# Spreading the adaLN modulation of two layers over the stages that follow it

### What is the reference?

```python
mod = (_silu(L0_c) @ L0_wmod).reshape(L0_c.shape[0], 6, 1, -1)      # wmod: 256 x 1536
sa, ca, ga, sb, cb, gb = (mod[:, 0], mod[:, 1], mod[:, 2], mod[:, 3], mod[:, 4], mod[:, 5])
ga = (2 * (ga >= 0) - 1) * jnp.maximum(jnp.abs(ga), 0.25)            # gb likewise
h = _layernorm(x, axis=-1) * (1 + ca) + sa
x = x + ga * mamba(h)                                                # layer 1: channel attention
h = _layernorm(x, axis=-1) * (1 + cb) + sb
x = x + gb * experts(h)                                              # 8 experts, top 2
```

### What does the change do?

`setup` is gone. Its work is in the Mamba stage and in routing:

- SyncE loads `cT`, batch 0's x, then layer 0's `wmod`, and then the weights. Both layers' `wmod`, rows and signs live in buffers of the scan (`su`, `delta`), their products in the PSUM of the scan.
- TensorE computes layer 0's columns first of all, and its rows at place 51 of batch 0; VectorE finishes the rows at place 55.
- Layer 1's `wmod` is loaded when `su[0]` is free after batch 6, and its columns and rows are computed behind batch 7's output products.
- The copies to `s_h0` are issued four per period in the first two scan periods; those to `s_h1` in layer 0's routing, after the clearing of the spare rows, which is there too.

```diff
-def setup(nc, io, keep):
...
+        wmod = [su[1 - ly][:, 0:3 * KD, :].rearrange("p a b -> p (a b)").rearrange("p (k n) -> p k n", k=KD) for ly in range(2)]
+        row = [delta[1 - ly][0:B, 0:3, :].rearrange("p a b -> p (a b)") for ly in range(2)]
+        rowp = [wp[0:B, 0, :], wp[0:B, 1, :], yacc[0:B, 0, :]]
+        colp = yacc[:, 1, 0:2 * KD * B].rearrange("p (c b) -> p c b", b=B)
...
         def _(sp):
+            for ly in range(2):
+                sp.dma_start(cT[:, ly], io["cT"][ly]).then_inc(c_in.sem, 16)
             sp.dma_start(x[:, :, :], one(x_dram, 0)).then_inc(x_in.sem, 16)
+            sp.dma_start(wmod[0], io["wmod"][0].rearrange("(k p) n -> p k n", p=P)).then_inc(wmod_in.sem, 16)
+            sp.dma_start(keep["ident"][:, :], io["ident"]).then_inc(ident_in.sem, 16)
...
-            for ly in range(2):
-                for b in range(B):
-                    sp.dma_start(io[f"h{ly}"][b * L:(b + 1) * L, 1, :], io["modrow"][ly][b:b + 1, 3 * D:].to_broadcast([L, D])).then_inc(gates_out.sem, 16)
+            sp.dma_start(keep["below"][:, :], io["below"]).then_inc(consts.sem, 16)
+            sp.dma_start(keep["iota"][:, :], io["iota"]).then_inc(consts.sem, 16)
...
+            def store_row(ly):
+                sp.wait_ge(row_ok.sem, row_ok.at(ly))
+                sp.dma_start(io["modrow"][ly], row[ly][:, 2 * D:]).then_inc(row_out.sem, 16)
...
+            def load_wmod1(b, par):
+                if isinstance(b, int) and b == B - 2:
+                    sp.wait_ge(t_mm.sem, t_mm.at(b, 2))
+                    sp.dma_start(wmod[1], io["wmod"][1].rearrange("(k p) n -> p k n", p=P)).then_inc(wmod_in.sem, 16)
+
+            def copy_gate(n):
+                def step(b, par):
+                    if not isinstance(b, int) or b >= 2:
+                        return
+                    if not before(b) and n == 0:
+                        sp.wait_ge(row_out.sem, row_out.at(0))
+                    rows = 4 * b + n
+                    sp.dma_start(io["h0"][rows * L:(rows + 1) * L, 1, :], io["modrow"][0][rows:rows + 1, 3 * D:].to_broadcast([L, D])).then_inc(gates_out.sem, 16)
+                return step
...
-            periods(sp, [(0, load_x), (57, store_bc), (101, load_tail), (116, store_x1), (127, store_h2)], unit)
+            periods(sp, [(0, load_x), (57, store_bc), (60, store_row0)] + [(67 + 8 * n, copy_gate(n)) for n in range(4)] + [ (101, load_tail), (107, load_wmod1), (116, store_x1), (127, store_h2)], unit)
             sp.wait_ge(x1_out.sem, 16 * B)
             sp.wait_ge(h2_out.sem, 16 * B)
             sp.wait_ge(gates_out.sem, gates_out.at(0))
+            sp.wait_ge(consts.sem, consts.at(0))
+            store_row(1)
+            sp.wait_ge(row_out.sem, row_out.at(1))
...
         def _(act):
+            act.wait_ge(c_in.sem, c_in.at(1))
+            nc.scalar.activation(sT[:, :, :, :], cT[:, :, :, :], ACT.Silu).then_inc(silu_c.sem, 1)
...
-                          (82, gated(0)), (98, gated(1)), (107, residual(0)), (109, residual(1)),
-                          (111, norm_x1), (113, offset_x1), (127, logits)], unit)
+                          (82, gated(0)), (98, gated(1)), (107, residual(0)), (109, residual(1)),
+                          (111, norm_x1), (113, offset_x1), (116, modulation1), (127, logits)], unit)
...
         def _(pe):
+            def rows(ly):
+                for n in range(3):
+                    for k in range(KD):
+                        mm_ = nc.tensor.matmul(rowp[n], sT[:, ly, k, :], wmod[ly][:, k, n * 512:(n + 1) * 512], start=(k == 0), stop=(k == KD - 1))
+                mm_.then_inc(row_mm.sem, 1)
+
+            def modulation1(b, par):
+                if isinstance(b, int) and b == B - 1:
+                    pe.wait_ge(wmod_in.sem, wmod_in.at(1))
+                    pe.wait_ge(h_ok.sem, h_ok.at(b))
+                    pe.wait_ge(z_ok.sem, z_ok.at(b))
+                    columns(1)
+                    rows(1)
...
+            pe.wait_ge(silu_c.sem, 1)
+            pe.wait_ge(wmod_in.sem, wmod_in.at(0))
+            columns(0)
             pe.wait_ge(ready.sem, 5 + MD)
...
-            periods(pe, events + [(100, out(0)), (102, out(1)), (104, out(2)), (105, out(3)), (120, turn2), (123, logits)], unit)
+            periods(pe, events + [(51, rows0), (100, out(0)), (102, out(1)), (104, out(2)), (105, out(3)), (107, modulation1), (120, turn2), (123, logits)], unit)
...
 def route(nc, io, keep, ly):
...
+        @block.sync
+        def _(sp):
+            if ly == 0:
+                sp.wait_ge(spare_ok.sem, 1)
+                for name in ("x1", "out"):
+                    sp.dma_start(io[name][T:].rearrange("(p s) d -> p (s d)", s=SPARE), spare[:, :]).then_inc(spare_out.sem, 16)
+                sp.dma_start(io["wtab"][0:1], spare[0:1, 0:1]).then_inc(spare_out.sem, 16)
+                sp.wait_ge(spare_out.sem, spare_out.at(0))
+                for b in range(B):
+                    sp.dma_start(io["h1"][b * L:(b + 1) * L, 1, :], io["modrow"][1][b:b + 1, 3 * D:].to_broadcast([L, D])).then_inc(gates_out.sem, 16)
+                sp.wait_ge(gates_out.sem, gates_out.at(0))
```

More of the change, by code:

```diff
@@ L235, in mamba @@
         hT2 = r.sb("hT2", [P, KD, L])
+        cT = r.sb("cT", [P, 2, KD, B])
+        sT = r.sb("sT", [P, 2, KD, B])
+        wmod = [su[1 - ly][:, 0:3 * KD, :].rearrange("p a b -> p (a b)").rearrange("p (k n) -> p k n", k=KD) for ly in range(2)]
+        row = [delta[1 - ly][0:B, 0:3, :].rearrange("p a b -> p (a b)") for ly in range(2)]
+        sgn = [delta[1 - ly][0:B, 3, :].rearrange("p (g d) -> p g d", g=2) for ly in range(2)]
         wp = r.ps("wp", [P, 2, L])
         yacc = r.ps("yacc", [P, 2, L])
+        rowp = [wp[0:B, 0, :], wp[0:B, 1, :], yacc[0:B, 0, :]]
+        colp = yacc[:, 1, 0:2 * KD * B].rearrange("p (c b) -> p c b", b=B)
         fb = [r.ps(f"fb{i}", [P, L]) for i in range(2)]
@@ L256, in mamba @@
         hT2_ok, lg_ok = r.sig("hT2_ok", 2), r.sig("lg_ok")
-        x1_out, h2_out, gates_out = r.sig("x1_out", 16), r.sig("h2_out", 16), r.sig("gates_out", 16 * 2 * B)
+        x1_out, h2_out, gates_out = r.sig("x1_out", 16), r.sig("h2_out", 16), r.sig("gates_out", 16 * B)
+        c_in, wmod_in, ident_in, consts = r.sig("c_in", 16), r.sig("wmod_in", 16), r.sig("ident_in", 16), r.sig("consts", 32)
+        silu_c, row_mm, row_cp, col_mm, mod_ok = r.sig("silu_c"), r.sig("row_mm"), r.sig("row_cp", 2), r.sig("col_mm"), r.sig("mod_ok", 2)
+        sign_step, row_ok, row_out, ones_ok = r.sig("sign_step", 4), r.sig("row_ok"), r.sig("row_out", 16), r.sig("ones_ok")
         block = ctx.enter_context(nc.Block())
@@ L343, in load_tail, with store_row0 @@
                 sp.dma_start(rep[:, :, :], src.rearrange("o (m d) -> o m d", m=4).to_broadcast([P, 4, D])).then_inc(rep_in.sem, 16)
+            def store_row(ly):
+                sp.wait_ge(row_ok.sem, row_ok.at(ly))
+                sp.dma_start(io["modrow"][ly], row[ly][:, 2 * D:]).then_inc(row_out.sem, 16)
+            def store_row0(b, par):
+                if not before(b):
+                    store_row(0)
+            def load_wmod1(b, par):
[11 more added lines that the diff above has]
+                return step
             def store_x1(b, par):
@@ L410, in turned @@
                     act.wait_ge(mm["in"].sem, mm["in"].at(b - 1))
+                else:
+                    act.wait_ge(mod_ok.sem, mod_ok.at(0))
                 for dh in range(KD):
@@ L430, in silu @@
                     act.wait_ge(t_mm.sem, t_mm.at(b - 2, 2))
+                if isinstance(b, int) and b == 1:
+                    act.wait_ge(row_mm.sem, row_mm.at(0))
                 act.wait_ge(ev["conv"].sem, ev["conv"].at(b))
@@ L465, in _, with columns @@
         def _(dve):
+            def columns(ly):
+                dve.wait_ge(col_mm.sem, col_mm.at(ly))
+                nc.vector.tensor_copy(keep["modT"][:, ly, 0:KD, :], colp[:, 0:KD, :]).then_inc(mod_ok.sem, 1)
+                nc.vector.tensor_scalar(keep["modT"][:, ly, KD:, :], colp[:, KD:, :], 1.0, None, ALU.add).then_inc(mod_ok.sem, 1)
+            def rows(ly):
+                dve.wait_ge(row_mm.sem, row_mm.at(ly))
+                nc.vector.tensor_copy(row[ly][:, 0:2 * L].rearrange("b (n c) -> b n c", n=2), wp[0:B, :, :]).then_inc(row_cp.sem, 1)
+                nc.vector.tensor_copy(row[ly][:, 2 * L:], yacc[0:B, 0, :]).then_inc(row_cp.sem, 1)
+                dve.wait_ge(row_cp.sem, row_cp.at(ly))
+                m = row[ly].rearrange("b (m d) -> b m d", m=6)
+                gate = m[:, 2:6:3, :]
+                nc.vector.tensor_scalar(sgn[ly], gate, 0.0, 2.0, ALU.is_ge, ALU.mult).then_inc(sign_step.sem, 1)
+                dve.wait_ge(sign_step.sem, sign_step.at(ly, 1))
+                nc.vector.tensor_scalar(sgn[ly], sgn[ly], 1.0, None, ALU.subtract).then_inc(sign_step.sem, 1)
+                dve.wait_ge(sign_step.sem, sign_step.at(ly, 2))
+                nc.vector.tensor_tensor(gate, gate, sgn[ly], ALU.mult).then_inc(sign_step.sem, 1)
```

(59 more changed lines are left out.)

### Where does the old version spend its time?

How to read it: one execution, slowest core, us unless ns; L and a number is a source line. 1 busy time by engine, 2 the same in 40 slices (tenths; PEclk the granted TensorE clock), 3 DMA queues, 4 the chain that set the end, 5 groups by cost and what they waited for, 6 DMA issues and landing times. The chain is left out here.

```text
span 3018.3 us, 32977 instructions
## 1 busy us (share of the span) xinstructions
PE 2542.8 (84%) x11182; PEld 1680.9 (56%) x11182; DVE 2189.5 (73%) x2031; ACT 1426.8 (47%) x2171; POOL 1336.6 (44%) x792
## 2 busy tenths in 40 slices
PE   5488898989898876569999947898989756999998
PEld 2233443434343322359999943444444335999998
DVE  1079999999999999554444426797979846777775
ACT  1264645554555543236566521322222013888886
POOL 0045565565556566357677510000000005877875
PEclk7799999999999978869999978998989866999999
DMA  7534554545455554234444340000000004888885
GB/s 170 90 106 134 146 151 134 155 132 154 125 159 138 148 147 132 84 108 107 101 110 114 60 121 0 14 32 24 14 28 14 28 29 133 253 260 252 258 255 152
DMA packets 233731, 360.03 MB, mean 119 GB/s; under 512 B 26195, under 2 KB 141651, under 8 KB 233635
## 3 DMA queue, kind: packets, MB, share of 16 engines
q1 hardware_dynamic: 195074, 299.73, 35.0%
q0 software_dynamic: 38400, 59.09, 8.9%
q10 hardware_dynamic: 160, 0.07, 0.0%
HBM read 320.16 MB, written 47.05 MB: 122 GB/s over the span
## 5 line engine op out<-in xcount | busy, mean ns | idle before, releaser
L573 POOL TENSOR_TENSOR mam_w<-mam_w,mam_bc 128x1024 f32<-128x1024 f32 x256 | 602.0, 2352 | 607.9 <-DVE mam_wp L484 607.9
L490 DVE TENSOR_TENSOR_SCAN mam_w<-mam_dA,mam_wp 128x1024 f32<-128x1024 f32 x256 | 585.5, 2287 | 39.6 <-ACT mam_dA L382 10.0
L602 PE MATMUL mam_yacc<-mam_w,keep_ident 128*128 128x512 f32 x1024 | 515.9, 630 | 105.8 <-POOL mam_w L573 104.8
L1871 PE MATMUL mix_bank<-mix_prod,keep_ident 128*128 128x512 f32 x864 | 404.7, 627 | 71.9 <-DVE mix_prod L1739 31.3
L602 PEld LDWEIGHTS mam_yacc<-mam_w,keep_ident 128*128 128x128 f32 x1024 | 193.2, 198 | 383.9 <-issue 196.5
L382 ACT ACTIVATE mam_dA<-mam_delta,mam_a_neg 128x511 f32<-128x511 f32 x512 | 332.5, 711 | 140.9 <-DVE mam_w L490 137.0
L751 POOL TENSOR_SCALAR rt_tile_id<-keep_iota,rt_tile 128x72 fp32r<-128x72 f32 (+1 forms) x64 | 41.5, 664 | 753.0 <-DVE rt_tile L864 753.0
L484 DVE TENSOR_TENSOR mam_wp<-mam_du,mam_bc 128x1024 f32<-128x1024 f32 x256 | 331.4, 1294 | 19.8 <-issue 2.1
L1871 PEld LDWEIGHTS mix_bank<-mix_prod,keep_ident 128*128 128x128 f32 x864 | 171.4, 201 | 291.4 <-issue 216.9
L644 PE MATMUL mam_fb<-mam_xs,mam_w_conv 128*128 128x512 f32 x512 | 238.7, 592 | 3.5 <-ACT mam_raw L388 3.5
L1114 PE MATMUL ex_hp<-ex_xTs,ex_w1s 128*128 128x256 f32 x1872 | 232.1, 284 | 7.1 <-issue 4.9
(11 more groups left out here) (256 smaller groups left out, 3760.2 us busy)
## 6 DMA issues: line engine op xcount, KB each, us to landing
mam_bc<-s_bc SPq DMA_DIRECT2D x256, 512.0 KB, 4.8
ex_w<-in_w SPq DMA_DIRECT2D x94, 1024.0 KB, 5.8
s_h<-s_modrow SPq DMA_DIRECT2D x16, 512.0 KB, 22.0
ex_b<-in_b SPq DMA_DIRECT2D x47, 128.0 KB, 3.1
mam_x<-in_x SPq DMA_DIRECT2D x8, 512.0 KB
mam_xres<-in_x SPq DMA_DIRECT2D x8, 512.0 KB, 7.5
mam_rep<-s_modrow SPq DMA_DIRECT2D x8, 512.0 KB, 8.5
s_x<-mam_x SPq DMA_DIRECT2D x8, 512.0 KB, 5.8
```

The source lines that it names most:

```text
L490: nc.vector.tensor_tensor_scan(w[q % 4][:, :, :].rearrange("p m t -> p (m t)"), dA[q % 4][:, :, :].rearrange("p m t -> p (m t)"), wp[:, :, ...
L573: nc.gpsimd.tensor_tensor(w[q % 4][:, :, :], w[q % 4][:, :, :], cn, ALU.mult).then_inc(hc_ok.sem, 1)
L602: ins = nc.tensor.matmul(yacc[:, m, :], ident[:, :], w[q % 4][:, m, :], start=False, stop=(q % NS == NS - 1))
L1871: mm = nc.tensor.matmul(bank[:, b0 + i, :], ident[:, :], prod[n % 4][:, 512 * i:512 * (i + 1)], start=a, stop=z)
```

### How long did it take before?

| What | Before |
|---|---|
| Time, median of 3 runs | 3029.17 us |
| Time of the profiled execution | 3020.14 us |
| Span of its trace | 3018.3 us |
| Modulation stage, until the first load of the Mamba stage | 33.9 us |
| First scan unit of batch 0 starts on VectorE | 165.4 us |
| Layer 0 routing | about 1276 to 1318 us |
| Busy share of the span: TensorE, VectorE, ScalarE, GpSimd | 84%, 73%, 47%, 44% |

### What was expected?

Up to the first scan, a chain of loads and engine steps, not one engine, was taken as the bound. Gains of 64 us less 22 given back made 42 us faster: 2,986 us, range 2,970 to 3,002.

### Did it help?

Faster: a run takes 1.3% less time than it did.

The changed kernel takes 2988.52 us (median of 4 runs, 2984.8 to 2993.19) beside 3027.82 us for the kernel before, run beside it: 39.3 us less, ratio 0.9865 (95% interval 0.9850 to 0.9879). Its profiled execution took 2987.32 us with a span of 2985.5 us. Every entry is the start of the named instruction, in us.

What follows compares the result with a forecast made beforehand.

Steps and rivals of the forecast that it cites:

- ScalarE's wait: Before the first scan: moving the gate copies behind the scan's start saves 31 us of ScalarE's 34.15 us idle for batch 1's input.
- The removed stage: Kernel start: without the modulation stage, the Mamba stage's chain, first load at 33.90 us, starts about 33 us earlier.
- first loads and columns: Kernel start: first loads, SiLU and columns together give back about 2 us.
- The row products of layer 0: TensorE's queue ahead of batch 1's convolution: these products delay the first decay, a full loss of 5.32 us.
- The scan: Scan: 8 us lost, about 3 to gate copies and about 5 to layer 1's weight load.
- eight copies beside the scan: Scan: eight 0.5 MB gate copies, 4.4 us each, ahead of the scan's loads cost about 3 us.
- the load of layer 1's weights: Scan: the queue's wait for this 1.5 MB load stops scan loads once, about 5 us lost.
- The drain: After the scan: layer 1's products are hidden, but its row is stored after the last h2 store, about 2 us lost.
- The routing: Layer 0's routing: spare rows (about 8 us) and eight gate copies (36 us) in sequence lengthen its 42 us by about 5.
- The rival: Scan and routing: full-length copy stalls (35 us), half-rate routing copies (72 us); 68 us more loss, about 3,055 us; slower: 0.03.

### Why was the prediction right, and which of its terms were off?

The prediction of 2,986 us (2,970 to 3,002) held the time of 2988.52. What it named as the gain is what the runs show: a load that no longer stands behind the gate copies, and an earlier start. It named the right reasons for the losses in the scan and the routing too, but the terms for the scan and the routing were about half of what one trace of each kernel shows, the term for the drain was too large, and TensorE's pace in the first projections was left out. That the time came so near is partly luck (last paragraph).

- **The main cause: batch 1's input stood in a queue behind sixteen gate copies.** These copies, 512 KB each, lay each batch's gate beside the rows that the experts gather later. The prediction counted 31 us for ScalarE's wait for it. In the traces the SiLU that ends batch 0's front starts 62.5 us earlier (70.31 instead of 132.84). Of these, 30.8 us are there when the convolution begins (31.55 instead of 62.38), and the other 31.7 come behind it, where the wait was. Experiments show the cause from both sides. With only the copies moved and the modulation stage kept, the kernel before took 2993.13 us, 29.6 less, and ScalarE did not wait for that input. With sixteen extra copies from the same tensor put ahead of batch 1's input, the changed kernel took 3024.27 us, 2.4 more than the kernel before, and ScalarE waited 42.80 us for that batch's norm; this wait is 8.7 us longer than the old one, and the moved copies are paid for as well, so the price of the order is read from the first of the two. Up to the experts' first gather the copies moved alone gain 25.0 us in the trace and the whole change 31.6, so the removed stage, after its work is paid for elsewhere, adds about 7. The Trainium skill ("DMA: Bandwidth & Descriptors", section "Queues, rings and completion order") says that each DMA engine consumes a queue's descriptors in ring order; the trace agrees, with an input that was issued at 107.71 us behind the copies and used at 124.44, and with the copies moved was issued at 51.21 and used at 54.94.
- **The removed stage: 33 us less 2 counted, 30.8 measured, by another way.** The first load is issued 32.3 us earlier, but the first norm starts only 28.0 us earlier (11.45 instead of 39.49). The small vectors that VectorE's earlier work waits for now come behind layer 0's 1.5 MB of weights (10.27 us), and the input's norm begins 9.8 us after the load's issue, not 5.6. The prediction put 2 us on first loads and columns, and 4.3 were lost. TensorE gave 2.8 us back, which the prediction had not thought of: the projections ahead of the first convolution took 9.4 us and not 12.2. In the kernel before the granted clock was 0.50 of full speed (1.2 GHz) from 47 to 59 us, after TensorE had been idle from about 28 to 47, and the last twelve of these projections took 7.83 us; in the changed kernel they took 5.39. The view prints 1.00 for the changed kernel from the start to 69 us, but its first four projections took 3.39 us, near the 3.75 of the kernel before, and where four such products later took 1.88 (at 36.70 us), so they did not run at the upper level (2.4 GHz) either. The idle stretch is not shown to be the reason: with only the copies moved TensorE was idle just as long, and the same twelve took 5.39 us.
- **The row products of layer 0 (its modulation rows, computed ahead of batch 1's convolution): 5.32 us counted in full, 5.3 measured.** They take 92.45 to 97.7 us, and the gain falls from 62.2 us in the product ahead of them (90.57 instead of 152.78) to 56.9 in the one behind (97.70 instead of 154.57).
- **The scan: 8 us counted, 15.9 measured.** The prediction gave 3 us to eight copies beside the scan, and they took up to 7.1 in its first two periods, in steps of at most 2.8; in the five other traces with the same copies these two periods lose 3.5 to 5.7. It gave 5 us to the load of layer 1's weights, which cost 8.6. The prediction had the right reason, the queue's wait for the output products with the scan loads behind it: with the load issued thirteen scan units later, where the queue did not have to wait, it cost nothing, and the kernel took 2977.58 us.
- **The drain, from the last scan to the routing: 2 us counted, 0.2 measured.** The store of layer 1's row was issued at 1232.21 us and SyncE waited 1.5 us for it, which ended with VectorE's logits at 1233.96.
- **The routing: 5 us counted, 8.9 measured.** The mis-sized term is the copy. From a DMA rate of 118 GB/s the prediction took 4.4 us for each; from the first issue at 1241.93 us to the end of SyncE's wait (1267.6 + 17.1) the eight took 42.8 us, 5.3 each. Clearing the spare rows ahead took 6.5 us, where 8 were counted. In three other kernels with the same clearing and copies the routing took 48.8, 49.0 and 50.4 us, 6.6 to 8.2 more than before. With the copies issued in the mixer it was back at 42.4 us.

The rival, copies that stop the scan for all of their length and run at half their rate in the routing, did not come: eight took at most 7.1 us of the scan and not 35, and the eight in the routing took 42.8 us and not 72.

Between one trace of each kernel the row products, the scan, the drain and the routing lost 30.3 us where 20 were counted, so the stages in which the change acts gained about 32 us (34 against a second trace of the kernel before) and not 42. The time moved by 39.3 us all the same. The first profiled execution of the kernel before was 7.7 us below its median; the span of the second is 39.1 us above the changed kernel's, but 5.6 of these come from the mixer, where nothing of the change acts. So the 2.5 us between the result and the forecast are no measure of the sum's precision.

### What carries over to other kernels?

Transfers that nobody waits for do harm by their place in a queue: look for the load that is issued behind them, and at who waits for it. When work leaves a stage of its own, give each piece a place where the engine or the queue that carries it has room, and check that no step in that place makes a shared queue wait, as the wait for a free buffer did here with a scan's loads behind it (8.6 us). A stage that moves no bytes hides transfers only up to its own length: eight copies alone fitted into a routing of 42.4 us, and with the clearing of the spare rows ahead of them it took 51.1.

### What did the runs show of the hardware?

- Sixteen copies of 512 KB from one DRAM tensor to another were issued in 62.78, 62.65 and 63.87 us when they read the scratch tensor of gate rows, and in 40.30 us when they read an input with rows of the same 1 KB. The windows below (length; busy of the five engines; clock, DMA share, GB/s), first of the run with the scratch tensor, then of that with the input, give 115 and 208 GB/s. The destination and the bytes were alike, and the place in the program nearly so (the copies from the scratch tensor began 6.7 us later, behind the filling of its rows); why the source matters was not tried.

```profile
24.00:100.00 76.00, 42.09 (x95) 17.48 (x93) 0.00 (x0) 7.53 (x11) 0.00 (x0) 0.83 0.78 115
```

```profile
18.00:60.00 42.00, 37.22 (x85) 16.39 (x86) 0.00 (x0) 8.32 (x14) 0.00 (x0) 1.00 0.91 208
```

- VectorE's two steps on 8x512 took 0.42 and 0.41 us when layer 0's rows were made, and 2.28 and 2.44 us in the drain, where GpSimd multiplied and added h2 in the same microseconds (timeline of the changed kernel). The Trainium skill ("SBUF — State Buffer", section "Who interferes with whom") says that a `tensor_scalar` of VectorE in a two-port mode and a GpSimd instruction exclude each other for the whole instruction; these rows agree, though no run took GpSimd's work away there. It cost nothing, as the logits came later.

```profile
99.65 0.42 DVE L428 TENSOR_SCALAR mam_delta<-mam_delta 8x512 f32<-8x512 f32 x1
...
1222.82 2.34 POOL L570 TENSOR_TENSOR mam_h<-mam_h,mam_rep 128x1024 f32<-128x1024 f32 x1 [19.01 <-ACT mam_h L350]
1223.16 2.28 DVE L428 TENSOR_SCALAR mam_delta<-mam_delta 8x512 f32<-8x512 f32 x1
1225.24 2.40 POOL L574 TENSOR_TENSOR mam_h<-mam_h,mam_rep 128x1024 f32<-128x1024 f32 x1
1225.47 2.44 DVE L430 TENSOR_SCALAR mam_delta<-mam_delta 8x512 f32<-8x512 f32 x1
```
